# Each head quad's softmax in two spans of four key blocks, rescaled to a common maximum

## The edit

The 32 blocks are run as 8 spans of 4 blocks, in the order quad 0 lower keys, quad 1 lower, quad 0 upper, quad 1 upper, then quads 2 and 3 each lower and upper. A lower span is shifted by the maximum over the lower 512 keys alone; the upper span by the maximum over all, through two shift rows of its own. The output sums of the lower span are copied to SBUF, multiplied by the exponential of the difference of the shifts, and added to those of the upper. GpSimd makes the shifts, ScalarE the 4 small exponentials. The maxima are taken in the order of the spans: 12 ahead of the first block instead of 21, and 52 within the first 21 blocks instead of 43 within the first 20. The diff, cut to its core:

```diff
-EARLY = 10
-CARRY = 5
-BLOCK_MAXIMA = (1, 1, 2, 3, 3, 2) + (2,) * 8 + (3, 2) * 3
-SHIFT_LAG = (1, 3, 3)
+EARLY = 12
+BLOCK_MAXIMA = (4, 3) + (2, 2, 3) * 6 + (3,)
+SHIFT_LAG = 2
 BLOCKS = NT
+HALF = BLOCKS // 2
+SPAN = ((0, 0), (1, 0), (0, 1), (1, 1), (2, 0), (2, 1), (3, 0), (3, 1))
+SPANS = len(SPAN)
+SPAN_MAXIMA = QD * OT
+LAST_SHIFT_AT = 21
...
-        MAX_ORDER = [(m, hd, t, 0) for m in range(NQ) for hd in range(QD) for t in range(OT)][:EARLY]
-        MAX_ORDER += [x for x in ((m, hd, t, half) for m in range(NQ) for half in range(HALVES) for hd in range(QD) for t in range(OT))
-                      if x not in MAX_ORDER]
-        LAST_MAX = [max(i for i, x in enumerate(MAX_ORDER) if x[0] == m) for m in range(NQ)]
+        MAX_ORDER = [(m, hd, t, half) for m, half in SPAN for hd in range(QD) for t in range(OT)]
+
+        def last_max(k):
+            return SPAN_MAXIMA * (k + 1) - 1
+
+        def block_of(b):
+
+            m, half = SPAN[b // HALF]
+            return m, half * HALF + b % HALF
...
             add(EARLY)
-            blocks.append([])
-            add(LAST_MAX[0] + 1 + CARRY - EARLY)
-            for n in range(NQ):
-                for t in range(BLOCKS):
-                    b = BLOCKS * n + t
-                    blocks.append([])
-                    add(BLOCK_MAXIMA[b] if b < len(BLOCK_MAXIMA) else 0)
-                    if n > 0 and t == OUT_AT:
-                        blocks[-1].append(("out", n - 1))
-                    if b == PART_AT:
-                        blocks[-1].append(("shift", NQ - 1))
-                    if b == PART_AT:
-                        blocks[-1].append(("part", 0))
+            for b in range(SPANS * HALF):
+                blocks.append([])
+                add(BLOCK_MAXIMA[b] if b < len(BLOCK_MAXIMA) else 0)
+                if b >= HALF and b % HALF == HALF - 1:
+                    blocks[-1].append(("out", b // HALF - 1))
+                if b == LAST_SHIFT_AT:
+                    blocks[-1].append(("shift", SPANS - 1))
...
+            for k in range(1, SPANS):
+                m, half = SPAN[k]
+                sp.wait_ge(bank_used, STREAM_AT["shift", k] + 1)
+                for i in range(SHIFTS):
+                    row = SP_ROWS + SHIFTS * half + i
+                    dst = q_st[row:row + 1, QD * m:QD * (m + 1), :].rearrange("s h (t q) -> s (h t) q", q=P)
+                    d(dst, shiftT[QD * OT * i:QD * OT * (i + 1), :]).then_inc(shift_dma, 16)
...
+            def shift_split(k):
+
+                (m, half), w = SPAN[k], QD * OT
+                if half == 0:
+                    pool.wait_ge(bank_used, STREAM_AT["max", last_max(k)] + 1)
+                    g.tensor_scalar(negm[:, k, :].rearrange("p (h t) -> p h t", h=QD), pmax[:, m, :, :, 0], -1.0, None, M).then_inc(low_max, 1)
+                    pool.wait_ge(low_max, m + 1)
+                else:
+                    pool.wait_ge(shift_max, m + 1)
+                g.tensor_copy(shifts[:, k, 0:w], negm[:, k, :]).then_inc(shift_high, 1)
+                pool.wait_ge(shift_high, k + 1)
+                g.tensor_tensor(out=shifts[:, k, w:2 * w], in0=negm[:, k, :], in1=shifts[:, k, 0:w], op=SU).then_inc(shift_done, 1)
+
+            def low_weights(m):
+
+                w = QD * OT
+                low, full = SPAN.index((m, 0)), SPAN.index((m, 1))
+                pool.wait_ge(shift_done, full + 1)
+                g.tensor_tensor(out=low_diff[:, m, :], in0=shifts[:, full, :], in1=shifts[:, low, :], op=SU).then_inc(low_diffs, 1)
+                pool.wait_ge(low_diffs, m + 1)
+                g.tensor_tensor(out=low_args[:, m, :], in0=low_diff[:, m, 0:w], in1=low_diff[:, m, w:2 * w], op=AD).then_inc(low_args_in, 1)
+
+            def low_scale(m):
+
+                pool.wait_ge(low_w_in, m + 1)
+                pool.wait_ge(bank_used, STREAM_AT["out", SPAN.index((m, 0))] + 1)
+                out = low_out_of(m)[:, :, :, 0:DH + 1]
+                by = low_w[:, m, :].rearrange("p (h t) -> p t h", h=QD).unsqueeze(3).to_broadcast([P, OT, QD, DH + 1])
+                g.tensor_tensor(out=out, in0=out, in1=by, op=M).then_inc(low_scaled, 1)
...
+            shift_split(1)
+            shift_split(2)
+            low_weights(0)
+            shift_split(3)
+            low_weights(1)
+            low_scale(0)
+            shift_split(4)
+            low_scale(1)
...
+            shift_split(5)
+            low_weights(2)
+            shift_split(6)
+            shift_split(7)
+            low_weights(3)
+            low_scale(2)
+            low_scale(3)
...
-                if i == LAST_MAX[m]:
+                if half == 1 and i == last_max(SPAN.index((m, 1))):
                     dve.wait_ge(bank_used, pos + 1)
-                    if m == 0:
...
+                    v.tensor_reduce(out=negm[:, SPAN.index((m, 1)), :], in_=pmax[:, m, :, :, :], axis=AX.X, op=ALU.max, negate=True).then_inc(shift_max, 1)
...
-            def attn_out(bank, pos, n):
-
-                pt = bank[:, 0:OWN].rearrange("p (t h d) -> p t h d", t=OT, h=QD)
-                if n > 0:
-                    dve.wait_ge(bank_used, STREAM_AT["out", n - 1] + 1)
-                v.reciprocal(rden[:, :, :].unsqueeze(3), pt[:, :, :, DH:DH + 1]).then_inc(astep, 1)
-                dve.wait_ge(astep, n + 1)
-                dst = attn[:, :, QD * DH * n:QD * DH * (n + 1)].rearrange("p t (h d) -> p t h d", h=QD)
-                v.tensor_tensor(out=dst, in0=pt[:, :, :, 0:DH], in1=rden[:, :, :].unsqueeze(3).to_broadcast([P, OT, QD, DH]),
+            def attn_out(bank, pos, k):
+
+                (m, half), summed = SPAN[k], slice(0, DH + 1)
+                pt, low = bank[:, 0:OWN].rearrange("p (t h d) -> p t h d", t=OT, h=QD), low_out_of(m)
+                if half == 0:
+                    v.tensor_copy(low[:, :, :, summed], pt[:, :, :, summed]).then_inc(bank_used, 1)
+                    return
+                if m > 0:
+                    dve.wait_ge(bank_used, STREAM_AT["out", SPAN.index((m - 1, 1))] + 1)
+                dve.wait_ge(low_scaled, m + 1)
+                v.tensor_tensor(out=low[:, :, :, summed], in0=pt[:, :, :, summed], in1=low[:, :, :, summed], op=AD).then_inc(low_summed, 1)
+                dve.wait_ge(low_summed, m + 1)
+                v.reciprocal(rden[:, :, :].unsqueeze(3), low[:, :, :, DH:DH + 1]).then_inc(astep, 1)
+                dve.wait_ge(astep, m + 1)
+                dst = attn[:, :, QD * DH * m:QD * DH * (m + 1)].rearrange("p t (h d) -> p t h d", h=QD)
...
-            stream(early[7:9])
-            stack_in(0)
-            stream(early[9:])
-            stack_in(1)
-            first_rows = LAST_MAX[0] + 2 - EARLY
-            stream(STREAM[1][:first_rows])
-            dve.wait_ge(rows_T, 1)
-            rows = slice(SP_ROWS, ST_ROWS)
-            v.tensor_copy(q_st[rows, QD // 2:QD, :].rearrange("s h q -> s (h q)"), rows_bank(1)[rows, 0:BANK]).then_inc(rows_in, 1)
-            stream(STREAM[1][first_rows:])
-            for b, entries in enumerate(STREAM[2:]):
+            stream(early[8:10])
+            stack_in()
+            stream(early[10:])
+            for b, entries in enumerate(STREAM[1:]):
...
                 dve.wait_ge(out_last, j + 1)
-                pt = last_out_bank(j).rearrange("p (h d) -> p h d", h=QD)
+                dve.wait_ge(low_scaled, NQ)
+                last, pt = last_out_bank(j).rearrange("p (h d) -> p h d", h=QD), low_out_of(NQ - 1)[:, j, :, :]
+                v.tensor_tensor(out=pt[:, :, 0:DH + 1], in0=last[:, :, 0:DH + 1], in1=pt[:, :, 0:DH + 1], op=AD).then_inc(low_summed, 1)
+                dve.wait_ge(low_summed, NQ + j)
...
+            act.wait_ge(low_rows_T, 1)
+            rows = slice(SP_ROWS, LOW_ROWS)
+            a.activation(q_st[rows, 0:QD, :].rearrange("s h q -> s (h q)"), T_BANK.bitcast(BF16)[rows, :], ACT.Copy).then_inc(low_rows_in, 1)
+            stack_in(0, 0, 1)
+            stack_in(1, 1, 2)
...
-            for n in range(NQ):
-                for t in range(BLOCKS):
-                    b = BLOCKS * n + t
-                    act.wait_ge(st_ready, b + 1)
-                    reach(act, pv_done, b - PROBS + 1)
-                    a.activation(probs[:, b % PROBS, :], (P01, P23)[b % 2][:, :], ACT.Exp).then_inc(p_ready, 1)
-                    if n > 0 and t == PV_LAG - 1:
-                        pv_copy(n - 1)
-            pv_copy(NQ - 1)
+            for b in range(SPANS * HALF):
+                act.wait_ge(st_ready, b + 1)
+                reach(act, pv_done, b - PROBS + 1)
+                a.activation(probs[:, b % PROBS, :], (P01, P23)[b % 2][:, :], ACT.Exp).then_inc(p_ready, 1)
+                k, t = divmod(b, HALF)
+                if b == 1:
+                    stack_in(0, 1, 3)
+                if k > 0 and t == PV_LAG - 1:
+                    pv_copy(k - 1)
+                m, half = SPAN[k]
+                if half == 1 and t == 0:
+                    act.wait_ge(low_args_in, m + 1)
```

(209 more changed lines are left out.)

75 lines of the change are left out of this document (31 added, 44 removed).

## The program it belongs to

```python
q, k, v = split(x_mod @ qkv_w)                  # 16 heads of 16
q, k = rope(rms(q, lnq_w), rms(k, lnk_w), pos)
scores = einsum('bhqd,bhkd->bhqk', q, k) / sqrt(16)
attn_out = einsum('bhqk,bhkd->bhqd', softmax(scores), v)
x = x + gate_msa * (attn_out @ proj_w + proj_b)
```

## Baseline

| | us |
|---|---|
| median of 3 runs (lowest, highest) | 207.76 (207.58, 207.82) |
| profiled execution, its own time | 207.67 |
| profiled execution, span of the slowest core | 205.9 |
| PE busy in it | 191.4 (93%) |
| DVE busy | 154.6 (75%) |
| ACT busy | 117.3 (57%) |
| POOL busy | 73.8 (36%) |
| L1258, DVE, the 64 maxima | 40.3, 681 ns each |
| L1676, ACT, the 32 exponentials | 31.0, 1021 ns each |
| L2016 and L2029, PE, scores and P·V of the blocks | 16.7 and 17.1 |

### One profiled run, no edit

The page is one execution under the profiler, slowest core; times in us unless marked ns, Lnnn a source line. Parts: engine busy times, 40 slices in busy tenths (PEclk is TensorE's granted clock), DMA queues, the critical chain, the costliest instruction groups (busy, mean ns, idle before and its releaser), DMA issues.

```text
span 205.9 us, 3778 instructions; the slowest of 8 cores (205.0 to 205.9 us)
## 1 busy us (share of the span) xinstructions
PE 191.4 (93%) x1378; PEld 135.4 (66%) x1378; DVE 154.6 (75%) x368; ACT 117.3 (57%) x196; POOL 73.8 (36%) x112
## 2 busy tenths in 40 slices
PE   8997889799999999999997997979999999999994
PEld 2456678578999699699683744435455455544993
DVE  4989998856888568979897899999998959117121
ACT  6055964348618748734985676246585678863120
POOL 5128101568997757416825645006000000001000
DMA  4999995000000000064028046780000000000001
GB/s 84 279 310 301 319 296 188 23 0 0 2 5 0 0 3 0 0 120 87 0 47 158 5 86 118 166 255 3 1 3 0 0 3 1 3 0 2 3 0 51
DMA packets 19586, 15.04 MB, mean 73 GB/s; under 512 B 13488, under 2 KB 17008, under 8 KB 19568
## 3 DMA queue, kind: packets, MB, share of 16 engines
q1 hardware_dynamic: 19568, 14.80, 27.0%
HBM read 11.38 MB, written 0.26 MB: 57 GB/s over the span
## 4 chain that ended last, share of the span: by engine, by line
PE 47%; DVE 29%; issue 9%; POOL 6%; ACT 6%; DMA 1%; POOLq 0%; SPq 0%; DVEq 0%; ACTq 0%
DVE pmax L1258 7%; PE P L2029 6%; PE P L1721 5%; PE P L2016 5%; PE P L1974 4%; PE P L1803 3%; PE P L1816 3%; PE P L1788 3%; PE P L1775 3%; PE P L2159 2%; POOL nrm L606 2%; PE P L1711 2%; PE P L1833 2%; DVE s_buf L1171 2%; DVE bn L842 1%
## 5 line engine op out<-in xcount | busy, mean ns | idle before, releaser
L1258 DVE TENSOR_REDUCE pmax<-P 128x1 f32<-128x512 f32 x64 | 40.3, 681 | 3.4 <-PE P L1974 3.2
L1676 ACT ACTIVATE s_buf<-P 128x1024 f32<-128x1024 f32 x32 | 31.0, 1021 | 13.7 <-PE P L2016 13.7
L1721 PE MATMUL P<-zeros_bf 128*128 128x512 bf16 x97 | 27.3, 415 | 1.3 <-DVE zeros_bf L939 1.0
L1974 PE MATMUL P<-work,q_st 96*128 96x512 bf16 x64 | 20.5, 382 | 2.9 <-DVE pmax L1258 1.2
L1816 PE MATMUL P<-w_hi,h_hi 128*128 128x256 f32 x64 | 19.2, 299 | 0.0
L1487 ACT ACTIVATE s_buf<-P,small 128x256 f32<-128x256 f32 x32 | 13.4, 469 | 9.5 <-PE P L1788 5.2
L1721 PEld LDWEIGHTS P<-zeros_bf 128*128 128x128 bf16 x97 | 9.9, 106 | 13.1 <-issue 4.3
L1816 PE MATMUL P<-w_hi,h_lo 128*128 128x256 f32 x64 | 18.1, 283 | 0.0
L1816 PE MATMUL P<-w_lo,h_hi 128*128 128x256 f32 x64 | 18.1, 283 | 0.0
L2029 PE MATMUL P<-s_buf,v_all 128*32 128x256 f32 x256 | 17.1, 385 | 0.2 <-ACT s_buf L1676 0.2
L1495 ACT ACTIVATE h_hi<-s_buf 128x512 fp32r<-128x512 f32 x16 | 9.8, 628 | 12.5 <-PE P L1816 12.3
(11 more groups left out here) (257 smaller groups left out, 427.5 us busy)
## 6 DMA issues: line engine op xcount, KB each, us to landing
v_all<-in_L_cond_W SPq DMA_DIRECT2D x2, 1024.0 KB, 18.0
work<-in_L_cond_adaln_w SPq DMA_DIRECT2D x1, 1536.0 KB, 23.7
s_buf<-in_L_cond_w_w SPq DMA_DIRECT2D x2, 640.0 KB, 8.3
work<-in_L_cond_Wm SPq DMA_DIRECT2D x1, 768.0 KB, 10.3
w_qkv<-in_L_cond_qkv_w SPq DMA_DIRECT2D x1, 768.0 KB, 13.3
s_buf<-in_L_cond_w_w SPq DMA_DIRECT2D x1, 704.0 KB, 5.0
x_tok<-in_x SPq DMA_DIRECT2D x2, 256.0 KB, 5.1
work<-in_L_cond_Wm SPq DMA_DIRECT2D x1, 512.0 KB, 5.4
```

The source lines that it names most:

```text
L1258: v.tensor_reduce(out=pmax[:, m, hd, t, half:half + 1], in_=bank, axis=AX.X, op=ALU.max).then_inc(bank_used, 1)
L1676: a.activation(probs[:, b % PROBS, :], (P01, P23)[b % 2][:, :], ACT.Exp).then_inc(p_ready, 1)
L1721: mm(bank, zeros_bf[:, :], zeros_bf[:, :].unsqueeze(1).to_broadcast([P, BANK // P, P]), start=True, stop=True)
L1974: return mm(bank, q_st[0:SP_ROWS, h, t * P:(t + 1) * P], k_st[0:SP_ROWS, h, half * BANK:(half + 1) * BANK], start=True, stop=True)
```

## Measured

Slower: a run takes 9.2% more time than it did.

| | before | after |
|---|---|---|
| median us (lowest, highest) | 207.76 (207.58, 207.82) | 226.69 (226.58, 227.03) |
| ratio to before (95% interval) | | 1.0916 (1.0895 to 1.0938) |
| profiled execution, its own time | 207.67 | 226.79 |
| span of its slowest core | 205.9 | 225.0 |

The changed kernel is slower by 19 us. The page of its slowest core: busy times, the slices of TensorE and of its granted clock, and three groups (busy us, mean ns, idle before and its releaser).

A forecast was written before the change was run, and what follows sets the result against it. The prediction took the row of maxima on VectorE as the bound, with TensorE nearly as full. TensorE's end 1.2 us earlier, plus 0.4 us behind it, made net minus 0.8 us: about 206.7 us, range 204.7 to 208.7 us.

The forecast's parts named there:

- The first scores at about 128.6 us: Start of the softmax: scores go after 12 maxima instead of 21, at about 128.6 us instead of 136.11 us.
- So the last maximum ends near 166.3 us: Row of maxima on VectorE: last one ends near 166.3 us, or up to 1 us earlier if gaps close.
- VectorE's own work: VectorE until the last maximum: 2.3 us of steps gone, 2.3 us of copies and additions added.
- After the last maximum 15.0 us: TensorE after the last maximum: 15.0 us instead of 17.1 us, ending near 181.0 us, 1.2 us earlier.
- One pair of blocks less: TensorE after the last maximum: about a pair of blocks less follows, minus 2.0 us.
- the wait for the last transfer: TensorE after the last maximum: the wait for the last shift's transfer, about 0.5 us, goes.
- 0.4 us behind the end: Behind TensorE's end: the addition of the low part stands on the path twice, plus 0.4 us.
- The strongest way to slower: Seven spans' shift and output steps stall full engines 0.3 us a span: 208.8 us; slower by over 0.2% given 0.24.

## Review

### Why the prediction was wrong

It said: 206.7 us, 1.1 us faster, as the maxima on VectorE set the stage and the earlier start of the softmax only moves work. Measured: 226.7 us, 19 us slower, ratio 1.0916.

**The main cause** is that TensorE waits, in its program's order, for the shifts of spans that now come twice as often and start much earlier, and runs at half clock behind those waits. The parts, each taken back on top of the ones before (us: difference of the ratios times 207.6 us):

| taken back | ratio | us less |
|---|---|---|
| nothing | 1.0916 | |
| on GpSimd, the MLP weights w_g2 times their gate, 3.43 us, ahead of the sixth span's shift | 1.0833 | 1.7 |
| the MLP weights' load ahead of the second span's shift rows | 1.0546 | 6.0 |
| shift transposes of spans 3 to 8 only two maxima (or one block) behind | 1.0404 | 2.9 |
| idle TensorE in two waits left (fillers in them) | 1.0245 | 3.3 |

That is 226.7 us at first and 212.8 us at last, so 13.9 of the 19 us are shown to be waits with the clock behind them. The largest is a collision on one DMA queue: 2.1 MB of weights were issued from 132.79 us on, the shift rows of the second span at 135.82 us behind them, landing 7.4 us later, while TensorE stood for 3.5 us. With the loads issued behind the fourth span's rows that wait was gone. The Trainium skill ("DMA: Bandwidth & Descriptors", section "Queues, rings and completion order") says that each DMA engine consumes the descriptors of a ring, its own list of the pieces of one queue's transfers, in their order. The traces agree: behind the loads such a transfer took 7.4 us, and 6.5 us behind them in their new place, against 1.7 us in the kernel before with no load ahead. Whether another queue would have been enough, or the DMA engines were simply busy, no run tells.

**Point by point.**

- *The first scores at about 128.6 us*: 129.16 us, 0.6 us later, near enough.
- *"So the last maximum ends near 166.3 us"*: it ended at 181.5 us. This is the step that failed. It had VectorE's own work nearly right, as the same as before: from about 125.2 us, where a pair of early maxima starts in both kernels, to the last maximum VectorE was busy for 39.5 us against 38.6. But it took VectorE for the engine that is never kept waiting. In that stretch VectorE stood idle for 16.7 us against 2.8, because TensorE, in order, stood at shift transposes and at shift rows, and ran its matmuls behind them at half clock.
- *That shifts and their rows come in time*: never written down, but the sum had a wait for a transfer only for the last span, and as a gain. The second span's rows are needed four blocks in, and the weight load, was not looked at. It starts after the last copy of the query and key stacks out of PSUM, which now stands behind two exponentials on ScalarE. Before, that load lay between 128.5 and about 139 us and the first such rows were issued at 146.0 us; the two moved towards each other by 4.3 and 10.2 us. The last stack copy also delayed the second span's shift itself: GpSimd waits for all stacks (132.65 us) and clears a strip of the MLP weights before it makes that shift, 1.5 us after the last maximum the shift needs. By the trace, about 1.5 of the 2.0 us of TensorE's first wait come from this order in GpSimd's program; no run changed it, so that isn't shown.
- *The clock*: not in the sum. The granted clock was 1.00 all through this stage before; after, it fell to half (1.2 GHz) in four stretches, each in or just behind a wait of 1.9 to 3.5 us on TensorE. Fillers put into the waits of the changed kernel alone, all waits left in, brought 3.2 us (ratio 1.0764). That is little beside the half-clock time, as the slow matmuls partly ran where TensorE would have waited for the transfer anyway, and as some fillers cost time themselves. The Trainium skill ("TensorE: Matmul & The Clock Gate", section "HAM oscillation — how this bites in real kernels") describes this pattern, a wait for data after which the next matmuls start cold; the trace agrees, eight score matmuls took 1.91 instead of 1.04 us behind the waits.
- *After the last maximum 15.0 us* instead of 17.1: it took 21.0 us (180.09 to 201.10), part of it at half clock. With the waits reduced and the clock at 1.00 it still took 17.9 us. One pair of blocks less followed, as forecast, and the wait for the last transfer went; but a wait for GpSimd's making of the last shift came in its place (1.9 us in the changed kernel, 0.9 us with the later transposes), and the copy of the attention part holds up the next output by 0.5 us. The sum itself didn't fit together either: with the last maximum 0.25 us earlier, at 166.3 us, its 15.0 us end near 180.0 us and not at 181.0 us, which would have made the forecast another microsecond faster.
- *0.4 us behind the end*: from the last P·V to the end 23.9 us against 23.6. Right.
- *The strongest way to slower* named the right place, stalls of the shift and output steps in each span, but took 0.3 us for a stall, for 208.8 us in all. Five of the stalls are 1.3 to 3.5 us, and the clock falls behind four of them.

**What stays open.** 5.1 us are left in the kernel with all four taken back (212.8 us). That is what the spans' added work and the waits still left cost together; neither was measured by itself. On a core of it at full clock the span is 209.9 us, 4.0 us above the slowest core of the kernel before. In its trace 2.0 us are the wait for the second span's shifts, filled and not removed, and 1.5 us waits for maxima around the start; but the kernel before has waits of 0.8 and 0.2 us for maxima there too, so these don't simply add up to the 4.0 us. To let GpSimd make the second span's shift ahead of its wait for all stacks is the edit left to try.

### What to carry to other kernels

Splitting a stage in spans to start it earlier multiplies its small serial chains (maximum, split, transpose, transfer) and gives each less time; find for each chain the latest time at which the in-order engine passes it, above all the first one, which has lost its lead. When a start moves earlier, look at what else is on that DMA queue at its new time: a bulk load that was long over may now stand ahead of a 2 KB transfer. Look likewise at what stands ahead of a small step in the program of the engine that makes it. And count an idle time on TensorE twice, once as the wait and once as the slower matmuls behind it, unless a later wait swallows the second.

### What the runs showed of the hardware

- TensorE's clock fell although it was only idle for about 2 us: in the changed kernel, on its slowest core, the granted clock was 0.93 in 132 to 133 us and 0.50 in the next microsecond, with TensorE idle from 132.2 to 134.2 us and busy for 0.6 to 0.8 of the four microseconds before that wait. It then stayed at half through 5 us of nearly full work.
- It also fell ahead of any long wait: in the kernel with all four parts taken back, on core 3 at 131.7 us, after waits of 0.5, 0.5 and 0.2 us only, with TensorE busy for 0.52 and 0.73 of the microseconds from 130 and from 131 us. And in the changed kernel the wait of 1.3 us at 174 us, on the core of the first point, had no fall behind it. So what a given wait costs in clock differs from core to core and place to place.
- The same wait on another core (core 2) was followed by the fall only at 135.8 us. The cores of this execution have spans of 221.1 to 225.0 us, 3.9 us apart, where those of the kernel before are 0.9 us apart.
- GpSimd's three steps for a shift (negate, round, subtract) took 0.9 us up to TensorE's transpose, from 133.27 to 134.20 us, in operations of 0.2 us on 8 columns.
